# Moving start-up transfers between two queues, and cutting DVE's key one-hots in two, in a one-core GNN layer

**Trace summary.** The page is one execution under the profiler, slowest core; times in us unless marked ns, Lnnn a source line. Parts: engine busy times, 40 slices in busy tenths (PEclk is TensorE's granted clock), DMA queues, the critical chain, the costliest instruction groups (busy, mean ns, idle before and its releaser), DMA issues.

```text
span 2284.8 us, 53822 instructions
## 1 busy us (share of the span) xinstructions
PE 2047.7 (90%) x18152; PEld 1984.9 (87%) x18152; DVE 2013.6 (88%) x4410; ACT 1995.9 (87%) x6980; POOL 1677.2 (73%) x1601
## 2 busy tenths in 40 slices
PE   0543899999999999999999999999999999999997
PEld 0532799999999999999999999999999999999986
DVE  1975999999999999999999999999999999999974
ACT  0347999999999999999999999999999999999943
POOL 4477777777777777777777777777777777777760
PEclk9766799999999999999999999999999999999998
DMA  6773222222222322222232223222222222323236
GB/s 100 206 206 94 52 59 59 62 60 62 60 63 60 63 60 61 61 61 61 61 62 63 62 59 64 59 63 60 63 60 63 60 60 61 62 60 63 59 112 222
DMA packets 171110, 171.65 MB, mean 75 GB/s; under 512 B 82808, under 2 KB 135082, under 8 KB 170706
## 3 DMA queue, kind: packets, MB, share of 16 engines
q0 software_dynamic: 50688, 104.63, 21.1%
q1 hardware_dynamic: 113844, 61.50, 10.6%
q10 hardware_dynamic: 6302, 2.06, 0.7%
HBM read 141.39 MB, written 26.66 MB: 74 GB/s over the span
## 4 chain that ended last, share of the span: by engine, by line
ACT 51%; PE 20%; DVE 13%; issue 8%; POOL 4%; ACTq 2%; DMA 1%; SPq 0%; DVEq 0%; POOLq 0%
ACT big L895 40%; PE ps L1436 11%; ACT gate_ring L891 9%; DVE big L1187 5%; PE ps L1421 4%; PE ps L1431 3%; POOL big L757 2%; DVE gate_ring L1171 2%; DVE key_hot L1157 1%; POOL big L751 1%; DVE lo_hot L1150 1%; PE ps L1442 1%; ACTq L848 1%; PE ps L1443 1%; DMA row_ring<-node_table,set_idx 1%
## 5 line engine op out<-in xcount | busy, mean ns | idle before, releaser
L766 POOL DMA_INDIRECT row_ring<-node_table,set_idx x1480 | 1565.6, 1058 | 466.3 <-issue 328.2
L895 ACT ACTIVATE big<-set_score,big 128x128 f32<-128x128 f32 x5096 | 1634.1, 395 | 80.9 <-PE ps L1436 80.9
L1436 PE MATMUL ps<-big 128*128 128x128 f32 x10192 | 1445.3, 281 | 0.0
L1436 PEld LDWEIGHTS ps<-big 128*128 128x128 f32 x10192 | 1262.7, 192 | 0.0
L1187 DVE TENSOR_TENSOR big<-ps,big 128x784 f32<-128x784 f32 x832 | 801.9, 964 | 5.5 <-PE ps L1431 4.1
L1421 PE MATMUL ps<-gate_ring,row_ring 128*128 128x64 f32 x2960 | 535.0, 263 | 79.3 <-DVE gate_ring L1171 74.2
L1421 PEld LDWEIGHTS ps<-gate_ring,row_ring 128*128 128x128 f32 x2960 | 453.1, 193 | 126.5 <-DVE gate_ring L1171 113.7
L1171 DVE SCALAR_TENSOR_TENSOR gate_ring<-lane,set_rel,gate_ring 128x64 f32<-128x64 f32 x1480 | 413.0, 279 | 137.6 <-ACT gate_ring L891 132.8
L891 ACT ACTIVATE gate_ring<-set_win,row_ring 128x64 f32<-128x64 f32 x1480 | 493.5, 342 | 37.6 <-DMA row_ring<-node_table,set_idx 32.1
L1431 PE MATMUL ps<-key_hot,lo_hot 128*128 128x196 bf16 x3328 | 426.1, 251 | 29.9 <-DVE key_hot L1157 25.5
L1157 DVE TENSOR_TENSOR key_hot<-lane_key,set_key 128x1568 bf16<-128x1568 bf16 x416 | 402.1, 967 | 0.0
(11 more groups left out here) (124 smaller groups left out, 924.8 us busy)
## 6 DMA issues: line engine op xcount, KB each, us to landing
row_ring<-node_table,set_idx POOLq DMA_INDIRECT x1480
big<-in_x_dram SPq DMA_DIRECT2D x48, 256.0 KB, 4.6
h_blk<-hT_spill SPq DMA_DIRECT2D x97, 64.0 KB
node_table<-big SPq DMA_DIRECT2D x24, 258.0 KB
hT_spill<-big SPq DMA_DIRECT2D x24, 256.0 KB
out_dram<-big SPq DMA_DIRECT2D x24, 256.0 KB
set_win<-dst_scores SPq DMA_DIRECT2D x148, 32.0 KB
set_score<-dst_scores SPq DMA_DIRECT2D x52, 64.0 KB
```

Of the source, the lines that this page charges most:

```text
L766: nc.gpsimd.indirect_dma_start(row_ring[:, t % ROWS_RING, :], None, table, bass.IndirectOffsetOnAxis(ap=set_idx[:, t // SET % 2, t % SET:t ...
L895: return nc.scalar.activation(a_buf[b % 2][:, h, :], set_score[:, b % 2, :], ACT.Sigmoid, bias=m_all[:, h, D:ROW])
L1436: return nc.tensor.matmul(ps[:, AM_BANK, 0:P], m_all[:, h, 0:D], a_buf[b % 2][:, h, :], start=h == 0, stop=h == HI - 1)
```

**Old kernel.**

| what | value |
|---|---|
| median of 3 runs (lowest, highest) | 2288.0 us (2287.12, 2291.27) |
| the profiled execution's own time, and its span | 2286.55 us, 2284.8 us |
| PE busy | 2047.7 us (90%) |
| DVE busy | 2013.6 us (88%) |
| ACT busy | 1995.9 us (87%) |
| POOL busy | 1677.2 us (73%) |
| chain that ended last, by engine | ACT 51%, PE 20%, DVE 13%, issue 8%, POOL 4% |

**Task.**

```python
h = relu(layernorm(x))                                   # x: 12500 x 128
att = sigmoid(h[src] @ W_att[:d] + h[dst] @ W_att[d:] + b_att)
agg = segment_sum((h[src] @ W_msg + b_msg) * att, dst)   # 400000 edges, dst sorted
gi, gh = agg @ W_ih.T + b_ih, h @ W_hh.T + b_hh          # 12500 x 384 each
r, z = sigmoid(i_r + h_r), sigmoid(i_z + h_z)
n = tanh(i_n + r * h_n)
h_new = (1 - z) * n + z * h
out = x + gamma * (h_new - mean(h_new, 0)) * rsqrt(var(h_new, 0) + 1e-5) + beta
```

**Modification.** ACT's transfers of the weight table move to SP, between two loads of x. The loads of src and dst rows go to ACT's program at chunk 1, the group destinations to chunk 2 (in two transfers, of 144 and 4 elements, so the count of `bases_loaded` is 48), the GRU weights from chunk 2 to chunk 4, and what consumes them goes one chunk later. The small store of `tile_starts` goes ahead of the large one. In the units, `lo_hots` goes from the third step of a beat to the first, and `key_hots` is two instructions of half the columns each, in the third and the fourth step; the odd eviction (second step) so lies between the low and the key one-hots.

```diff
@@ SP, at the beginning
-            for c in range(4):
-                load_x(c)
+            load_x(0)
+            load_x(1)
+            sp.dma_start(w_table[:, 0:D], W_msg).then_inc(table_consts, 16)
+            sp.dma_start(w_table[:, D:ROW], W_att[0:D, :]).then_inc(table_consts, 16)
+            sp.dma_start(w_table[:, ROW:WIDE], W_att[D:2 * D, :]).then_inc(table_consts, 16)
...
+            load_x(2)
+            load_x(3)
@@ ACT, at the beginning
+                act.dma_start(stored[TILES - 5:TILES].rearrange("(o n) -> o n", o=1),
+                              starts[TILES - 5:TILES].rearrange("(o n) -> o n", o=1)).then_inc(starts_stored, 16)
                 act.dma_start(stored[0:TILES - 5].rearrange("(k n) -> k n", k=16),
                               starts[0:TILES - 5].rearrange("(k n) -> k n", k=16)).then_inc(starts_stored, 16)
-                act.dma_start(stored[TILES - 5:TILES].rearrange("(o n) -> o n", o=1),
-                              starts[TILES - 5:TILES].rearrange("(o n) -> o n", o=1)).then_inc(starts_stored, 16)
-            act.dma_start(w_table[:, 0:D], W_msg).then_inc(table_consts, 16)
...
-            for rows, edges in ((src_rows, src), (dst_rows, dst)):
-                act.dma_start(rows.bitcast(I32).rearrange("g (c e) -> g c e", c=2),
-                              edges[0:GROUPS * GEDGES].rearrange("(c g e) -> g c e", c=2, e=GEDGES)).then_inc(sparse_loaded, 16)
-            with nc.allow_non_contiguous_dma(reason="one destination per group of tiles"):
-                act.dma_start(group_at[:, :], dst[0:GROUPS * GEDGES].rearrange("(o g e) -> o g e", o=1, e=GEDGES)[:, :, 0]
-                              ).then_inc(bases_loaded, 16)
-            act.dma_start(bad_all[:, :], dst[GROUPS * GEDGES:GROUPS * GEDGES + 1].rearrange("(o e) -> o e", o=1)
-                          ).then_inc(bases_loaded, 16)
@@ ACT, in the chunk loop
+                if c == 1:
+                    for rows, edges in ((src_rows, src), (dst_rows, dst)):
+                        act.dma_start(rows.bitcast(I32).rearrange("g (c e) -> g c e", c=2),
...
                 if c == 2:
+                    firsts = dst[0:GROUPS * GEDGES].rearrange("(o g e) -> o g e", o=1, e=GEDGES)[:, :, 0]
+                    even = GROUPS - GROUPS % 16
+                    with nc.allow_non_contiguous_dma(reason="one destination per group of tiles"):
+                        act.dma_start(group_at[:, 0:even], firsts[:, 0:even]).then_inc(bases_loaded, 16)
+                        act.dma_start(group_at[:, even:GROUPS], firsts[:, even:GROUPS]).then_inc(bases_loaded, 16)
...
+                if c == 4:
                     act.dma_start(gates_nat[:, 0:3, :], W_ih.rearrange("(g o) d -> o g d", o=P)).then_inc(gru_consts, 16)
...
@@ DVE, one-hots
-            def key_hots(b, batch):
-                first = 2 * batch * BATCH
-                nc.vector.tensor_tensor(
-                    key_hot[:, batch % 2, :, :, :],
...
+            def key_hots(b, batch, half):
+                tiles = slice(half * (BATCH // 2), (half + 1) * (BATCH // 2))
+                first = 2 * (batch * BATCH + tiles.start)
+                return nc.vector.tensor_tensor(
+                    key_hot[:, batch % 2, tiles, :, :],
...
-                    if builds and i in (2, 3) and next_batch(u, beat):
+                    if builds and i in (0, 2, 3) and next_batch(u, beat):
                         b, batch = next_batch(u, beat)
-                        if i == 2:
+                        if i == 0:
                             if batch == 0:
                                 keys_ready(dve, b)
                             wait_reuse(dve, pairs_built, u * (2 * BEATS) + 2 * beat)
                             lo_hots(b, batch)
+                        elif i == 2:
+                            key_hots(b, batch, 0)
                         else:
-                            key_hots(b, batch)
+                            key_hots(b, batch, 1).then_inc(hots_ready, 1)
```

More of the change, by code:

```diff
@@ L573, in after_new @@
                     load_h(k + 2)
-            for c in range(4):
-                load_x(c)
+            load_x(0)
[3 more added lines that the diff above has]
+            sp.dma_start(w_table[:, ROW:WIDE], W_att[D:2 * D, :]).then_inc(table_consts, 16)
+            sp.dma_start(b_table[:, 0:D], b_msg.rearrange("(o d) -> o d", o=1).broadcast_to((P, D))).then_inc(table_consts, 16)
+            sp.dma_start(b_table[:, ROW:WIDE], b_att.rearrange("(o d) -> o d", o=1).broadcast_to((P, 1))
+                         ).then_inc(table_consts, 16)
+            load_x(2)
+            load_x(3)
             for c in range(CHUNKS + 3):
@@ L866, in _ @@
                                          ).then_inc(std_done, 1)
-                if c == 2:
+                if c == 1:
+                    for rows, edges in ((src_rows, src), (dst_rows, dst)):
+                        act.dma_start(rows.bitcast(I32).rearrange("g (c e) -> g c e", c=2),
+                                      edges[0:GROUPS * GEDGES].rearrange("(c g e) -> g c e", c=2, e=GEDGES)
+                                      ).then_inc(sparse_loaded, 16)
+                if c == 2:
+                    firsts = dst[0:GROUPS * GEDGES].rearrange("(o g e) -> o g e", o=1, e=GEDGES)[:, :, 0]
[3 more added lines that the diff above has]
+                        act.dma_start(group_at[:, even:GROUPS], firsts[:, even:GROUPS]).then_inc(bases_loaded, 16)
+                    act.dma_start(bad_all[:, :], dst[GROUPS * GEDGES:GROUPS * GEDGES + 1].rearrange("(o e) -> o e", o=1)
+                                  ).then_inc(bases_loaded, 16)
+                if c == 4:
                     act.dma_start(gates_nat[:, 0:3, :], W_ih.rearrange("(g o) d -> o g d", o=P)).then_inc(gru_consts, 16)
@@ L876, in _ @@
                     act.dma_start(beta_c[:, :], beta.rearrange("(d o) -> d o", o=1)).then_inc(gru_consts, 16)
-                if c == 4:
+                if c == 5:
                     act.wait_ge(sparse_loaded, 32)
                     nc.scalar.copy(src_rows, src_rows.bitcast(I32)).then_inc(src_cast, 1)
-                if 6 <= c < 16:
-                    keep_edges(c - 6)
+                if 7 <= c < 17:
+                    keep_edges(c - 7)
                 if c == 20:
@@ L1059, in sparse_windows @@
                 dve.wait_ge(sparse_loaded, 32)
-                dve.wait_ge(bases_loaded, 32)
+                dve.wait_ge(bases_loaded, 48)
                 rows = dst_rows.bitcast(I32).rearrange("g (c e) -> g c e", c=2)
@@ L1153, in lo_hots @@
                         (P, BATCH // 2, P, 2)), ALU.is_equal)
-            def key_hots(b, batch):
-                first = 2 * batch * BATCH
-                nc.vector.tensor_tensor(
-                    key_hot[:, batch % 2, :, :, :],
-                    lane_key[:, :].rearrange("p (h w) -> p h w", w=2).unsqueeze(1).broadcast_to((P, BATCH, HI, 2)),
-                    set_key[:, b % 2, first:first + 2 * BATCH].rearrange("p (j w) -> p j w", w=2).unsqueeze(2).broadcast_to(
-                        (P, BATCH, HI, 2)), ALU.is_equal).then_inc(hots_ready, 1)
+            def key_hots(b, batch, half):
[3 more added lines that the diff above has]
+                    key_hot[:, batch % 2, tiles, :, :],
+                    lane_key[:, :].rearrange("p (h w) -> p h w", w=2).unsqueeze(1).broadcast_to((P, BATCH // 2, HI, 2)),
+                    set_key[:, b % 2, first:first + BATCH].rearrange("p (j w) -> p j w", w=2).unsqueeze(2).broadcast_to(
+                        (P, BATCH // 2, HI, 2)), ALU.is_equal)
             def next_batch(u, beat):
@@ L1215, in _ @@
             lo_hots(0, 0)
-            key_hots(0, 0)
+            key_hots(0, 0, 0)
+            key_hots(0, 0, 1).then_inc(hots_ready, 1)
             bases = {}
@@ L1403, in _ @@
                     last.then_inc(rows_summed, 1)
-                if 5 <= c < 15:
-                    if c == 5:
+                if 6 <= c < 16:
+                    if c == 6:
                         pe.wait_ge(rows_found, 1)
-                    turn_edges(c - 5)
+                    turn_edges(c - 6)
                 if c == 19:
```

**Forecast.** It took POOL's gathers and, before them, ACT's issuing of transfers to bound the start, and nearly full ACT, PE and DVE the units. 2288 - 22 (start) - 4 (units) = 2262 us, range 2240 to 2283 us.

**Effect.** The kernel now needs 0.54% more time.

| what | before | after |
|---|---|---|
| median (lowest, highest) of 8 runs each | 2287.25 us (2283.94, 2291.27) | 2299.27 us (2296.59, 2301.71) |
| ratio to before, 95% interval | | 1.0054 [1.0043, 1.0065] |
| span of the profiled execution | 2284.8 us | 2299.7 us |
| first and last row gather of POOL, start | 187.9 and 2218.5 us | 188.2 and 2234.4 us |

The changed kernel is slower by 12 us. The last line says where: the units begin at the same time in both traces, so the start gained nothing, and the 12 us (15 in the two profiled executions) come up between the first and the last row gather.

A forecast was written before the change was run, and what follows sets the result against it.

The forecast's parts named there:

- 22 us of gain at the start: Start: ACT's square roots begin at about 10 us, so the chunk 7 count and POOL's gathers come earlier; 22 us gained.
- 4 us in the units: Units: more even work between masks may shrink PE's and ACT's waits; small gain of 4 us, wide uncertainty.
- In the units ACT, PE and DVE are all nearly full: Units: the engines the prediction took as nearly full, before weighing added DVE work against shorter waits.
- The added instructions cost 0.05 to 0.06 us each: Units: cutting the key one-hots adds about 415 instructions, 22 us of DVE work, against 106.3 us of gate waits.
- The rival named: Units: odd eviction 0.6 us later in 416 beats, DVE's 22 us doubled through PE; about 2298 us; slower 0.12.
- the count at chunk 7: Start: counting for which POOL stands idle 30.6 us; predicted some 20 to 25 us earlier, moving everything behind POOL's gathers.
- 19.18 us and 9.31 us: Start: ACT's time issuing the group destinations and the next small transfer, before its first square root at 43.8 us.
- 10 to 18 us to return: Start, chunk 2: stall expected back at the group destinations, still issued by ACT close behind src and dst loads.

The follow-up runs named there:

- the small transfers first: Changed start with the one-hots of before, group destinations and one-element transfer issued at chunk 1 before src and dst, against the kernel before: 2287.76 us, ratio 0.9991.
- the two memsets: Kernel before plus a memset of one column, then of 64 columns, behind each beat's key one-hots: 2292.18 us, ratio 1.0008, and 2290.36 us, ratio 1.0006.

**Why the prediction was wrong.**

The forecast was 37 us too low: 22 us of gain at the start and 4 us in the units did not come, and 12 us of loss did. The main cause of the loss is POOL. With a tenth of its row gathers left out, the changed kernel was 4.6 us behind the kernel before with the same left out, instead of 12.0 us; so about 7 us hang on the gathers. They run back to back with pauses of 0.30 us, a gather that starts well inside a one-hot of DVE is held up until 0.8 us after its end, and with the cut key one-hots in their new places the 1480 gathers take 17 us more in all. When a row comes late, ACT waits for it, and DVE and PE wait for ACT.

This path from the gathers to the time is clearest with the cut of the key one-hots alone: 10 us lost, and ACT's waits for rows in the units up from 1.2 to 11.5 us. In the changed kernel it is seen only in part. In the units ACT waits 2.1 us for rows; most waits come after them, 28.8 us against 18.9 before. There, behind ACT's last dense gate, 3 of the 15 us between the two profiled executions come up (104.6 us to the end before, 107.7 changed), and none in the pair with the tenth left out (105.6 and 104.8 us). With the changed start alone these late waits were 26.4 us and no time was lost, so part of this can be chance. How the rest of the 7 us comes about is not shown.

- **"In the units ACT, PE and DVE are all nearly full": the list lacked the engine that is full.** This is the step that failed in the units: POOL had no term. The page gave POOL 73% busy, which looks like idle time. But the waits are 0.30 us after every one of the gathers: 1058 ns and 0.30 us make 1.36 us, and 28.3 gathers per unit (1470 tiles over 52 units) 38.4 us, which is about the median length of a unit in both traces (38.5 and 38.6 us). Not that POOL alone sets it: with a tenth of the gathers left out, the kernel before took the same time (2288.5 us). What reserve there was stood in the ring of rows: between the end of a gather and the start of its gate lay 7.4 us in the median of the units before, 6.8 in the changed kernel, 5.2 with the cut alone and 3.5 with the low one-hots in the first step, against 9.2 with a tenth of the gathers left out.
- **"The added instructions cost 0.05 to 0.06 us each, 22 us of DVE work, against 106.3 us of waits; in return the waits of PE shrink; a small gain of 4 us": wrong sign.** The size of the work was about right, DVE's busy time rose by 29.0 us. DVE had room for it and still waits 88.0 us for gates. But PE's waits for masks at the weight loads rose from 84.1 to 99.1 us instead of shrinking, and the cut alone, with all else as before, cost 10 us, with gathers of 1070 ns. The mean of the gathers by itself does not measure a loss: with the changed start alone it was 1064 ns, and no time was lost (2289.6 against 2289.9 us).
- **The rival named, a late odd eviction and DVE's added work in full, 2298 us, hit the time (2299.3 us) and not the mechanism, which was luck.** With a tenth of the gathers left out, DVE's added work and PE's waits for masks stay (2041.9 us busy, 97.3 us of waits at the weight loads), but only 4.6 us of the loss. What the place of the low one-hots does is larger: moved to the first step with the key one-hots whole, the kernel took 2379.3 us, because the gathers took 1132 ns in the mean and ACT waited 81.8 us for rows. In the second step, where the odd eviction is not put off, it took 2326.8 us, with gathers as before, and PE waited 97.7 us for masks ahead of its matmuls, 52.5 before. The change as made avoids most of this; that it does so because the first half of its key one-hots stands in the third step is argued, not shown.
- **The start, a gain of 22 us, came to nothing; this is the largest wrong term.** The prediction had the count at chunk 7 come 20 to 25 us earlier; it began at 76.1 us, against 75.9 before. With the changed start alone and the one-hots of before, the kernel took 2289.6 us against 2289.9. ACT's first square root did come 35 us earlier. I took ACT's 19.18 us and 9.31 us in the issue of transfers for a stall that order can remove, and allowed 10 to 18 us to return; 17.1 us returned, and behind it 15.0 us for the one-element transfer and 14.5 us for x. With the small transfers issued first, the 17.1 and the 15.0 us were gone, 19.07, 16.16 and 14.1 us stood at three other transfers, and the time stayed (2287.8 against 2289.3 us): the stall was a sign of transfers still under way, not of the small transfer at which it stood. Mean GB/s of the last column over 76 us, to where chunk 7 is counted, is 113 before, 114 changed and 115 with the small transfers first:

```profile
0.00:76.00 76.00, 16.46 (x82) 15.12 (x83) 28.20 (x139) 10.63 (x18) 28.07 (x41) 0.91 0.62 113
```

```profile
0.00:76.00 76.00, 15.68 (x73) 14.05 (x74) 28.11 (x138) 8.80 (x16) 28.15 (x41) 0.83 0.67 114
```

```profile
0.00:76.00 76.00, 16.90 (x81) 15.12 (x82) 29.56 (x139) 10.34 (x18) 28.18 (x41) 0.71 0.64 115
```

  (Stretch, length, busy us and instructions of PE, PEld, DVE, ACT and POOL, granted clock, DMA share, GB/s.) All three have moved 8.6 to 8.75 MB by 76 us, about when the count begins, in whatever order. The Trainium skill, DMA: Bandwidth & Descriptors, section "Issuing engines are not separate DMA queues", says that transfers begun by different engines run on the same DMA engines and interleave, whichever began them; the traces agree as far as these rates go, the move of five transfers from ACT to SP freed ACT's program and not the transfers. Which property of them is the limit, the bytes or the 15,000 packets, was not tried.
- **What is left of the loss.** In both kernels PE's granted clock falls to half (1.2 of 2.4 GHz) for a few us in some units, at the change of blocks, where PE pauses between the products of one block and the next. Such a unit lasts 39.3 to 41.1 us instead of about 38.5. In the changed kernel, stretches of 4, 3, 4 and 4 us around one fall (columns as above):

```profile
944.00:948.00 4.00, 4.00 (x40) 4.00 (x39) 3.45 (x8) 4.00 (x16) 2.83 (x3) 1.00 0.24 52
948.00:951.00 3.00, 1.61 (x14) 1.24 (x13) 2.97 (x9) 3.00 (x12) 2.38 (x3) 1.00 0.24 57
951.00:955.00 4.00, 4.00 (x25) 4.00 (x24) 3.90 (x11) 1.04 (x6) 3.08 (x4) 0.57 0.33 70
955.00:959.00 4.00, 4.00 (x40) 4.00 (x40) 3.30 (x9) 4.00 (x15) 3.09 (x4) 1.00 0.31 68
```

  PE was busy 1.61 of 3 us, and then runs 25 matmuls in 4 us instead of 40. Counted in stretches of 1 us from 260 to 2200 us, there are 4 such falls in the kernel before and 8 in the changed one, 4 and 7 in the pair with a tenth of the gathers left out; the other profiles with the one-hots of before (the start alone, the small transfers first, the two memsets) have 3 to 6. With the cut alone there are 4, so its 10 us are not made of falls; with the low one-hots in the second step there are 12, and falls are a part of its 37 us. Each fall costs about 1.5 us, so three more could be most of the 4.6 us that stay when POOL has room. But the units without a fall are 0.08 us longer in the mean too, with and without room for POOL, some 4 us over all of them, and the two profiled executions with the tenth left out were 10.2 us apart, not 4.6. So the falls and the longer units are argued from one profile of each kernel; no run takes either away, and this part of the loss stays open.

**What to carry to other kernels.**

Read an engine's pauses one by one before calling it idle: 73% busy with the same short pause after every instruction is an engine without idle time, even where another engine sets the pace as well. Where POOL issues gathers all the time, count what DVE does with two SBUF operands against POOL, not only against DVE, and test a new order of DVE's work by the waits for rows, not by the mean time of a gather alone. A stall in the issue of a transfer can tell that earlier transfers are still under way; here moving them to another engine's program, and changing their order, moved the stall and not the work behind it.

**What the runs showed of the hardware.**

A row gather issued by POOL that starts well inside a DVE comparison of two SBUF operands (the one-hots, 0.68 and 0.97 us) ends 0.8 us after that instruction, or the one-hot right behind it, has ended, and takes up to 2.26 us in the kernel before, against 0.94 us beside an eviction that reads PSUM. It is not the bf16 of the one-hots: in the changed kernel 34 of the 103 gathers over 1.4 us end 0.8 us after an f32 instruction of the GRU update that reads two SBUF operands (it writes `h_blk`), the other 69 after a one-hot. The Trainium skill, SBUF — State Buffer, section "Who interferes with whom", says that a DVE instruction with two SBUF inputs contends with a GpSimd instruction that reads SBUF; the traces agree for gathers, which take their row numbers from SBUF. The same section infers that such an instruction doesn't hold up the writing of a transfer's descriptors, from a probe in which it did not stall transfers; here the gathers are held up, so for a gather with row numbers in SBUF the measurement decides.

A memset of one or of 64 columns (0.06 and 0.11 us by itself) behind a one-hot added only 10 to 15 ns to DVE's busy time per beat (4.2 and 6.1 us over 415): instructions this small ran mostly beside their neighbours.
